# Normalising the probabilities of a tile in two halves on GpSimd

### What does this kernel compute?

```python
sim1 = jnp.einsum('bhid,bhjd->bhij', q, k_l)       # 2048 tokens x 64 landmarks per head
attn1 = jax.nn.softmax(sim1, axis=-1)
out = attn1 @ (attn2_inv @ (attn3 @ v))
out = out.transpose(0, 2, 1, 3).reshape(b, n, d)
out = out @ Wout + bout
x = _layernorm(x + out, axis=-1)
x = _layernorm(x + _L0_ffn_ref(x, L0_ffn_rhs), axis=-1)
```

### Which lines change?

GpSimd issues two instructions of 128 x 512 for a tile (heads 0 to 7, then 8 to 15) where it issued one of 128 x 1024, and each adds one to the semaphore `b_norm`. Before each group of four transposes TensorE waits for the half that the group reads; before, it waited once a tile, ahead of the first group.

```diff
                     elif kind == "NO":
                         pool.wait_ge(b_sum, tile + 1)
-                        pr = PR[:, s, :].rearrange("p (h m) -> p h m", m=LM)
-                        nc.gpsimd.tensor_tensor(pr, pr, SM[:, s, :].rearrange("p (h a) -> p h a", a=1).to_broadcast(
-                            [P, HEADS, LM]), ALU.mult).then_inc(b_norm, 1)
+                        for half in range(2):
+                            heads = slice(half * (HEADS // 2), (half + 1) * (HEADS // 2))
+                            pr = PR[:, s, :].rearrange("p (h m) -> p h m", m=LM)[:, heads, :]
+                            nc.gpsimd.tensor_tensor(pr, pr, SM[:, s, heads].rearrange("p (h a) -> p h a", a=1).to_broadcast(
+                                [P, HEADS // 2, LM]), ALU.mult).then_inc(b_norm, 1)
...
                             w = bank_free(b, st, last)
-                        if half == 0:
-                            pe.wait_ge(b_norm, b * TILES + d * 2 + s + 1)
+                        pe.wait_ge(b_norm, (b * TILES + d * 2 + s) * 2 + half + 1)
                         for k in range(4):
                             p = 4 * half + k
                             mm = nc.tensor.transpose(w[:, k * P:(k + 1) * P], PR[:, s, p * P:(p + 1) * P], IDENT[:])
```

### What did one profiled run look like?

One profiled execution on the slowest core, in us unless ns is written; L12 is line 12 of the kernel. 1 busy time (PEld: TensorE's weight loads), 2 busy tenths in 40 slices (PEclk: granted clock), 3 DMA queues, 4 the chain that ended last, 5 costly groups with the idle time before them and its releaser, 6 DMA issues.

```text
span 3131.4 us, 68715 instructions
## 1 busy us (share of the span) xinstructions
PE 2931.9 (94%) x25793; PEld 2597.1 (83%) x25856; DVE 2220.3 (71%) x4205; ACT 1653.5 (53%) x2957; POOL 1165.9 (37%) x1644
## 2 busy tenths in 40 slices
PE   2999989999899998999989999999999999899997
PEld 2888878988789887898878887889878898788885
DVE  5558866588665886568865698556885579855786
ACT  2444665456644565445654456544565446644455
POOL 3003770047600575005840158301682026800276
PEclk9999999999999999999999999999999999999998
DMA  5001220022200221011210112101221021200111
GB/s 213 1 29 55 75 76 2 29 68 62 76 2 29 75 75 56 2 55 56 67 56 2 62 58 68 46 1 62 65 65 42 2 75 63 64 32 22 34 48 48
DMA packets 83635, 157.83 MB, mean 50 GB/s; under 512 B 8256, under 2 KB 41024, under 8 KB 78656
## 3 DMA queue, kind: packets, MB, share of 16 engines
q1 hardware_dynamic: 83264, 152.99, 14.5%
HBM read 114.43 MB, written 38.54 MB: 49 GB/s over the span
## 4 chain that ended last, share of the span: by engine, by line
PE 67%; issue 10%; POOL 9%; ACT 5%; DVE 5%; DMA 3%; SPq 1%; POOLq 0%; ACTq 0%; DVEq 0%
PE WORK L490 8%; PE WORK L492 8%; PE WORK L491 8%; PE EB L628 8%; PE EB L607 4%; PE WORK L596 4%; PE SBANK L490 3%; PE EB L490 3%; PE SBANK L491 3%; PE SBANK L492 3%; PE EB L492 2%; PE SBANK L587 2%; PE EB L491 2%; PE EB L711 2%; PE SBANK L588 2%
## 5 line engine op out<-in xcount | busy, mean ns | idle before, releaser
L304 POOL TENSOR_TENSOR TINY<-HALF 128x1 f32<-128x1 f32 x8 | 1.5, 193 | 1298.9 <-PE SBANK L588 1298.9
L467 POOL TENSOR_TENSOR PR<-PR,SM 128x1024 f32<-128x1024 f32 x128 | 242.6, 1906 | 286.4 <-DVE SM L1070 286.4
L946 DVE SCALAR_TENSOR_TENSOR KT<-WORK,BIAS,KT 64x512 fp32r<-64x512 f32 x256 | 192.0, 750 | 151.1 <-ACT KT L755 148.0
L490 PE MATMUL WORK<-WSH,XH 128*128 128x256 f32 x1024 | 293.2, 286 | 6.1 <-issue 6.0
L490 PE MATMUL SBANK<-XH,WQH 128*128 128x256 f32 x1024 | 295.0, 288 | 0.0
L1029 DVE TENSOR_TENSOR ETB<-WORK,ETB 128x512 fp32r<-128x512 f32 x256 | 174.6, 690 | 167.4 <-ACT ETB L821 165.3
L491 PE MATMUL WORK<-WSL,XH 128*128 128x256 f32 x1024 | 289.8, 283 | 0.0
L492 PE MATMUL WORK<-WSH,XL 128*128 128x256 f32 x1024 | 289.8, 283 | 0.0
L492 PE MATMUL SBANK<-XH,WQL 128*128 128x256 f32 x1024 | 289.5, 283 | 0.0
L491 PE MATMUL SBANK<-XL,WQH 128*128 128x256 f32 x1024 | 289.3, 283 | 0.0
L755 ACT ACTIVATE KT<-WORK,BIAS 64x512 fp32r<-64x512 f32 x256 | 174.9, 683 | 207.2 <-PE WORK L492 203.5
(11 more groups left out here) (174 smaller groups left out, 9294.2 us busy)
## 6 DMA issues: line engine op xcount, KB each, us to landing
XRAW<-in_turned_dram SPq DMA_DIRECT2D x64, 512.0 KB, 4.2
XR<-_attn_hidden_states_dram SPq DMA_DIRECT2D x128, 256.0 KB, 2.7
out_dram<-ZB SPq DMA_DIRECT2D x128, 256.0 KB, 2.1
WSH<-wv_split SPq DMA_DIRECT2D x8, 1024.0 KB, 5.2
WSL<-wv_split SPq DMA_DIRECT2D x8, 1024.0 KB, 7.2
WSH<-wo_split SPq DMA_DIRECT2D x8, 1024.0 KB, 4.9
WSL<-wo_split SPq DMA_DIRECT2D x8, 1024.0 KB, 7.0
QRHS<-q_kept SPq DMA_DIRECT2D x8, 512.0 KB, 5.3
```

Of the source, the lines that this page charges most:

```text
L467: nc.gpsimd.tensor_tensor(pr, pr, SM[:, s, :].rearrange("p (h a) -> p h a", a=1).to_broadcast([P, HEADS, LM]), ALU.mult).then_inc(b_norm, 1)
L490: nc.tensor.matmul(out_ap, lh, rh, start=start, stop=False)
L946: ins = nc.vector.scalar_tensor_tensor(KT[other, q, toks], w[r, :], BIAS[r, G + g:G + g + 1], KT[r, q, toks].bitcast(F32), ALU.add, sub)
```

### How long did it take before?

| what | before |
|---|---|
| median of 3 runs | 3138.37 us (3137.19 to 3141.53) |
| profiled execution | 3133.37 us, span 3131.4 us |
| busy: TensorE, VectorE, ScalarE, GpSimd | 94%, 71%, 53%, 37% |
| chain that ended last, by engine | TensorE 67%, issue 10%, GpSimd 9%, ScalarE 5%, VectorE 5% |
| normalisation on GpSimd (line 467) | 242.6 us busy, 128 times |

### Did it help?

New time over old: 1.0024, so close to no change.

The kernel with the change took 3147.16 us (median of 20 runs), the kernel before 3141.65 us in the same 20 rounds; the ratio is 1.0024, with a 95% interval of 1.0014 to 1.0034. So it is slower by 5.5 us by the medians and by about 7 us by the ratio. No change at all is excluded; whether the change is more or less than the 0.2% that the prediction took as its border, the interval does not tell. Runs of one kernel scatter by some 18 us, and the runs that take longer have the lower mean granted clock of TensorE: over the timed runs the mean is 0.9818 after the change and 0.9836 before it (the 29 runs beside the first four experiments). The two profiled executions differ by more than the medians (3145.3 against 3131.4 us, clock 0.981 against 0.986), so their difference is not the price of the change.

A forecast was written before the change was run, and what follows sets the result against it. TensorE, busy for 94% of the span, was taken as the bound. At most 0.6 us back, 2 us lost through GpSimd and nothing for TensorE's added waits gave 3140.5 us, range 3134 to 3151 us.

The forecast's parts named there:

- the 0.2% that the prediction took as its border: Whole kernel: faster by over 0.2% chance 0.09, within 0.2% 0.67, slower by over 0.2% 0.24.
- the 2 us: GpSimd's 128 additional instructions, 18 us more work: at most 4.5 us reaches the end, part swallowed, counted as 2 us.
- a term put at nothing: TensorE, before 128 groups of transposes: one more wait each, already satisfied when it arrives, counted as nothing.
- No measurable change: Whole kernel: 3140.5 us predicted, within 0.2% of the kernel before, chance 0.67.
- TensorE hardly stands still before the transposes of the probabilities: TensorE, before the 1024 transposes: 0.0 us idle into WORK, 0.6 us into SBANK, so at most 0.6 us comes back.
- The early release: TensorE, first four transposes of a tile: may start an estimated 0.95 us earlier; at most 0.6 us comes back in all.
- The price of an instruction on GpSimd: GpSimd's normalisation: a fixed 0.14 us per instruction, 128 more instructions, 18 us more work.
- The rival: TensorE's waits for YB and the added waits: about 3158 us, slower by 0.6%; chance of slower by over 0.2% 0.24.
- The first: Before most waits for YB: 0.14 us paid twice per pair of tiles, 69 waits at 0.28 us.
- The second: TensorE, before the groups of transposes: the additional waits are not free; no separate size given.

The follow-up runs named there:

- the first four experiments: Against the kernel before: TensorE's waits alone, 3146.28 us; whole change with only the last duo split, 3147.15; all but it split, 3142.47; eight pieces a tile, 3216.09.

### Why the time lies in the range although the reason was wrong

The forecast was 3140.5 us, 2 us more than before, in a range of 3134 to 3151 us; 3147.16 us was measured, 5.5 to 7 us more than the kernel before. That it lies in the range is in part luck: the 2 us were GpSimd's, and the greater part came from a term put at nothing. "No measurable change" did not come out, since the interval (1.0014 to 1.0034) excludes 1.

The main cause of the measured 0.24% is TensorE's part of the change, the wait before each group of four transposes and what it adds to TensorE's program, which was counted as nothing. With that part alone, and GpSimd's instruction left whole, the kernel took 3146.28 us, 1.0022 times the kernel before (1.0008 to 1.0036), against 1.0024 for the whole change. On a kernel with less scatter (a cast on ScalarE moved behind the product that ends the pseudo-inverse) it cost 8.7 us alone, the whole change 9.8 us, and GpSimd's two instructions alone 2.7 us; these parts do not add up exactly, and a median of five or six such runs is uncertain by 1 to 2 us. One run does not fit well: with TensorE's waits and GpSimd's instruction split for all but the last pair of tiles of a batch, the kernel took 3142.47 us, 1.0009 (0.9996 to 1.0023). Its interval overlaps with the others, so it does not refute the cause.

Step by step:

- That TensorE hardly stands still before the transposes of the probabilities was right: 0.6 us in all before the change, 0.0 us after. The early release works: TensorE comes to the second tile's transposes of a batch's last duo (pair of tiles) 0.25 us sooner, and gives it back at the next wait, for YB, which ScalarE writes once GpSimd's statistics are done.
- The price of an instruction on GpSimd, 0.14 us, was right: a pair of tiles went from 3.77 to 4.05 us, and GpSimd's normalisation rose by 18.3 us where 18 us were worked out.
- That about 2 us of this reach the end was right in size, as far as 1.6 us in the trace and 2.7 us in the runs tell, and wrong in place. It was put at the start of a batch's second stage, where the chain of waits runs through GpSimd. It is lost in the last duo, where the wait for YB grew from 3.00 to 3.42 us: net 0.20 us a batch, 1.6 us. A chain that runs through an engine does not say that the engine has no slack there.
- The rival had two halves. The first, 0.28 us before most of 69 waits for YB and 3158 us, did not happen: those waits grew by 2.5 us in all, and the one place in a batch accounts for all of it (8 times 0.42 us, less what other waits lost). The second, that TensorE's additional waits are not free, is what the runs show.
- The step that failed is the last one, that TensorE's additional wait is "already satisfied when it arrives; I count nothing for it". It is satisfied, and there is less than 0.1 us of idle time in front of the transposes, and yet the kernel with these waits alone is as slow as the whole change. The prediction left out two things: what an additional wait adds to TensorE's program, and what a short idle stretch costs in clock.

How the satisfied waits cost time is shown only in part. Where they stand they cost nothing that the traces show: idle time apart, outside the stretches at the lower clock the same matmuls follow one another as fast as without the change, to within 1.3 us over the run. In the trace TensorE's sequencer has 112 more register operations and 112 more ALU operations over the run, and 104 fewer semaphore instructions: 120 instructions more. The register operations are not the price, since the kernel with GpSimd's two instructions and one wait a tile has them too and took 2.7 us more (with 112 fewer semaphore instructions it runs as many sequencer instructions as before).

The place where time is lost that could be found is the jump back of the loop over the batches. With the cast moved, TensorE's idle time there was 11.5 us with the waits alone and 7.9 us without the change, three jumps taking 2.3 to 2.4 us instead of at most 1.7 us. At those three jumps, and at no others in that trace, two 16 KB packets of instructions are loaded at once, the later one in 2.04 to 2.14 us instead of about 1.0 us; no kernel without the additional waits has two at once at any of 21 jumps, and kernels with them have it at 17 of 56. Behind two of the three jumps TensorE ran its matmuls 0.22 us apart instead of 0.12 us, at 1.2 GHz instead of 2.4 GHz. That accounts for 3.6 us of idle time and some of the clock in a pair of traces 6.7 us apart.

The Trainium skill, Runtime: NRT & Kernel Launch, section Instruction fetch mechanics, says that a taken branch to a place that is not loaded forces the target's instructions to be fetched before execution goes on. The trace agrees: with the cast moved and without the change TensorE is idle at six of seven jumps for 1.2 to 1.7 us, with no releaser but "issue" named, and it goes on 1.7 to 1.8 us after the packet of instructions has landed. That the longer program is what makes this worse is argued, not shown: the program was never made longer without the waits, and the profiled execution of the change, which took 3147.13 us, has no jump over 1.2 us and no two packets at once. So the jumps are not what made that execution slow.

Between the two first traces the clock is the larger part: TensorE's busy time grew by 11.4 us with the same matmuls, of 13.9 us between the spans. Over the timed runs the mean granted clock was 0.9836 before, 0.9818 after, and 0.9822 with TensorE's waits alone. Why the waits lower it in a typical run stays open; the wait at the end of the pseudo-inverse is not needed for it, since the difference was still 9.8 us without that wait.

### What carries over to other kernels?

A wait that is already satisfied may show no time where it stands, and the kernel that holds it can still be slower; before splitting a hand-over, ask not only whether anyone waits for it but what it adds to the program of the bounding engine, and look at the jump back of a loop too. Follow a delay on a helper engine to each place where the bounding engine waits for it: here the chain through that engine had slack, and another place had none. Where two traces of the same work differ in the bounding engine's busy time, look at the granted clock first, and settle small differences on a variant whose runs scatter less.

### What was not expected of the hardware?

Short idle stretches of TensorE cost more than they last. Moving one cast on ScalarE took away waits of 12.3 us in the trace (1.2 to 2.6 us, once in each of seven batches). It made the kernel 27.3 us faster by the medians (3114.45 us against 3141.77 us) and 17.5 us faster between the two profiled executions, of which the one before was among the fastest of its kernel. The mean granted clock rose from 0.9827, in the runs of the kernel before beside it, to 0.9882, and the scatter of the runs fell from 18 us to 3 us.
